# A graph network with two layers on one core: order of the head's loads and of GpSimd's work on h and y0

### Which function is being tuned?

```python
# x: [16,512,256], adj: [16,512,512]; 16 batches, each on its own; f32 throughout
h = relu(layernorm(x))
# L0: hypergraph layer, H = (adj != 0)
def conv(x, W, b):
    Dn, Be = 1/(H @ adj[0]), 1/H.sum(0)
    m = Be * (H.T @ (x @ W.T))
    return Dn * (H @ m) + b
x = x + (conv(layernorm(relu(conv(h, W1, b1))) * gamma + beta, W2, b2) + h)
# L1: scores e from two columns, row-normalised transition, 3 hops
h = relu(layernorm(x))
Xw = h @ Wv + bv
a = adj * exp(leaky_relu((Xw @ aw[:256])[None, :] + (Xw @ aw[256:])[:, None] + ab))
T = a / a.sum(-1)
x = x + relu(h @ Wk[0] + T @ h @ Wk[1] + T @ T @ h @ Wk[2] + sum(bk))
```

### Which lines change?

GpSimd: skip, h_hi and h_lo are made by quarters, right after xin + b2 and ahead of x1's additions; the bias of y0 is added only after the low parts of a. ScalarE: h earlier, between x and relu; y10's copies 2 and 3 between the items of nt and a. Head: the order of loads, W2's means between u and z, W2's scaling by VectorE ahead of z, w1_lo on VectorE, m of batch 0 by rows of h, the sums of adj behind m, fewer filler products.

```diff
-FIRST_WAIT = 45
+FIRST_WAIT = 32
@@ sync: order of loads; w1, gamma, beta, w2 first, then w_row, b2, the rest
-            sp.dma_start(b2_row[:, :], rows(b2, D)).then_inc(ld_b2, 16)
             load_adj(first, 0, 0)
             load_adj(first, 0, 1, adj_late)
-            load_w_row(first, 0)
             sp.dma_start(adjt_sb[:, 0], tiles_of(adjt_tiles, first, 0)).then_inc(ld_at, 16)
             sp.dma_start(w1_f, w1_t.rearrange("(c p) n -> p c n", p=P)).then_inc(ld_w1, 16)
+            sp.dma_start(gam_c[:, :], gamma).then_inc(ld_w2, 16)
+            sp.dma_start(bet_c[:, :], beta).then_inc(ld_w2, 16)
+            sp.dma_start(w2_f, w2_t.rearrange("(c p) n -> p c n", p=P)).then_inc(ld_w2, 16)
+            load_w_row(first, 0)
+            sp.dma_start(b2_row[:, :], rows(b2, D)).then_inc(ld_b2, 16)
@@ gpsimd
-            pool.wait_ge(ld_b2, 16)
+            def h_parts(s):
+                o = 1 - s.par
+                if s.next:
+                    wait(pool, pe_m, at(s, 0))
+                    for t in range(TI):
+                        wait(pool, ac_hf, at(s, 1, t))
+                        wait(pool, po_xb, at(s, 1, t))
+                        pool.tensor_tensor(skip[:, o, t, :], skip[:, o, t, :], h_f[:, t, :],
+                                           ALU.add).then_inc(po_skip, 1)
+                        pool.tensor_scalar(h_hi[:, t, 0:D], h_f[:, t, :], 1.0, 0.0, ALU.mult,
+                                           ALU.add).then_inc(h_hi_made, 1)
+                        wait(pool, h_hi_made, at(s, 1, t))
+                        pool.tensor_tensor(h_lo[:, t, :], h_f[:, t, :], f32(h_hi[:, t, 0:D]),
+                                           ALU.subtract).then_inc(h_lo_made, 1)
...
                         pool.tensor_tensor(skip[:, o, c, :], xin[:, c, :], b2_row[:, :], ALU.add).then_inc(po_xb, 1)
+                if s.k not in (-1, 0):
+                    h_parts(s)
...
-                if s.next and s.k != -1:
-
-                    pool.tensor_scalar(h_hi[:, :, 0:D], h_f[:, :, :], 1.0, 0.0, ALU.mult,
-                                       ALU.add).then_inc(h_hi_made, 4)
-                    wait(pool, h_hi_made, at(s, 1))
-                    pool.tensor_tensor(h_lo[:, :, :], h_f[:, :, :], f32(h_hi[:, :, 0:D]),
-                                       ALU.subtract).then_inc(h_lo_made, 4)
-                if s.next:
-
-                    wait(pool, po_xb, at(s, 1))
-                    pool.tensor_tensor(skip[:, o], skip[:, o], h_f[:, :, :], ALU.add).then_inc(po_skip, 4)
+                if s.k == 0:
+                    h_parts(s)
                 if s.prev:
+                    wait(pool, dv_alo, at(s, -1))
                     for t in range(TI):
                         wait(pool, ac_y10, at(s, -1, t))
                         pool.tensor_tensor(y10[:, t, D:], y10[:, t, D:], bk_row[:, :], ALU.add).then_inc(po_y0, 1)
@@ scalar
                 x_of(0)
                 x_of(1)
-                relu(0)
                 x_of(2)
                 x_of(3)
+                if s.k != 0:
+                    h_of(0)
+                relu(0)
+                if s.k != 0:
+                    h_of(1)
                 relu(1)
+                if s.k != 0:
+                    h_of(2)
                 relu(2)
                 xt_of(0)
                 relu(3)
                 xt_of(1)
...
+                if s.k != 0:
+                    h_of(3)
                 relu_v(0)
                 relu_v(1)
-                if s.k != 0:
-                    h_of(0)
-                    h_of(1)
                 y2_of(0)
-                if s.k != 0:
-                    h_of(2)
...
                 exp(3)
+                nt_hi(2)
                 hi_of_a(1)
-                nt_hi(2)
+                if s.here:
+                    y10_out(2)
                 nt_hi(3)
                 hi_of_a(2)
+                if s.here:
+                    y10_out(3)
                 eps_of_rows()
                 if s.k == 0:
                     for t in range(TI):
                         h_of(t)
-                if s.here:
-                    y10_out(2)
-                    y10_out(3)
                 hi_of_a(3)
@@ tensor
+            def means_of_w2():
+
+                pe.wait_ge(su_rows, 2)
                 for c in range(TH):
                     mm(ps1[:, 0, 0:D], beta_f[:, c, :], w2_f[:, c, :], c == 0, c == TH - 1)
                 for c in range(TH):
-                    mm(ps1[:, 0, D:2 * D], gam_f[:, c, :], w2_f[:, c, :], c == 0, c == TH - 1)
+                    last = mm(ps1[:, 3, 0:D], gam_f[:, c, :], w2_f[:, c, :], c == 0, c == TH - 1)
+                last.then_inc(su_gam, 1)
...
                 if s.k == 0:
                     products_of_weights()
-                    keep_clock_up(ps1[:, 3, :], 28)
...
-                    wait(pe, dv_inc, at(s, 1))
-                    wait(pe, h_lo_made, at(s, 1))
+                    if s.k != -1:
+                        wait(pe, dv_inc, at(s, 1))
+                        wait(pe, h_lo_made, at(s, 1))
+                    if s.k == -1:
+                        for i in range(TI):
+                            pe.wait_ge(dv_inc, i + 1)
+                            for t in range(TI):
+                                pe.wait_ge(h_hi_made, i + 1)
+                                mm(ps0[:, t, 0:D2], inc[:, o, i, col(t)], h_hi[:, i, :], i == 0, False)
+                            for t in range(TI):
+                                pe.wait_ge(h_lo_made, i + 1)
+                                last = mm(ps0[:, t, 0:D], inc[:, o, i, col(t)], h_lo[:, i, :], False, i == TI - 1)
+                                if i == TI - 1:
+                                    last.then_inc(pe_m, 1)
+                        return
@@ vector
                 if s.k == 0:
                     u_lo(0)
                     u_lo(1)
+                    dve.wait_ge(su_gam, 1)
+                    for c in range(TH):
+                        last = dve.scalar_tensor_tensor(w2_f[:, c, :], w2_f[:, c, :], gam_c[:, c:c + 1],
+                                                        ps1[:, 3, 0:D], ALU.mult, ALU.subtract)
+                    last.then_inc(su_w2, 1)
...
-                    sums(0)
-                    sums(1)
-                else:
+                elif s.k != 0:
                     sums(2)
                     stats_x(0, 2)
                     sums(3)
...
+                if s.k == -1:
+                    dve.wait_ge(su_w1hi, 1)
+                    dve.tensor_tensor(w1_lo[:, :, :], w1_f, f32(w1_hi[:, :, :]), ALU.subtract).then_inc(su_w1lo, 1)
                 be_tile(0)
...
                 m_lo(3)
                 if s.k == -1:
+                    for t in range(TI):
+                        sums(t)
+                if s.k == 0:
                     sums(2)
                     sums(3)
+                    for t in range(TI):
+                        stats_x(t, 2)
```

More of the change, by code:

```diff
@@ L199, in build @@
         gam_f = adjt_sb[:, 1, 0, :].rearrange("p (a b) -> p a b", b=P)
-        ld_w1, ld_w = sem("ld_w1"), sem("ld_w")
+        ld_w1, ld_w2, ld_w, su_gam = sem("ld_w1"), sem("ld_w2"), sem("ld_w"), sem("su_gam")
         ld_x, ld_a, ld_at, ld_wr, st_out = (sem(n) for n in ("ld_x", "ld_a", "ld_at", "ld_wr", "st_out"))
@@ L257, in rows @@
             return ap.rearrange("(a n) -> a n", a=1).broadcast_to([P, n])
-        n_w = 14
+        n_w = 11
         block = ctx.enter_context(nc.Block())
@@ L277, in _ @@
                 sp.dma_start(xin[:, c, :], x_t[c]).then_inc(ld_x0[c], 16)
-            sp.dma_start(b2_row[:, :], rows(b2, D)).then_inc(ld_b2, 16)
             load_adj(first, 0, 0)
             load_adj(first, 0, 1, adj_late)
-            load_w_row(first, 0)
             sp.dma_start(adjt_sb[:, 0], tiles_of(adjt_tiles, first, 0)).then_inc(ld_at, 16)
             sp.dma_start(w1_f, w1_t.rearrange("(c p) n -> p c n", p=P)).then_inc(ld_w1, 16)
-            loads = [
-                (w2_f, w2_t.rearrange("(c p) n -> p c n", p=P)),
+            sp.dma_start(gam_c[:, :], gamma).then_inc(ld_w2, 16)
[3 more added lines that the diff above has]
+            sp.dma_start(b2_row[:, :], rows(b2, D)).then_inc(ld_b2, 16)
+            loads = [
+                (b1_row[:, :], rows(b1, HID)),
+                (wv_f, wv_t.rearrange("(c p) n -> p c n", p=P)),
+                (bv_c[:, :], bv),
+                (aw_c[:, :, :], aw),
+                (ab_c[:, :], rows(ab, 1)),
+                (bk_f[:, 0, :], rows(bk[0], D)),
+                (bk_f[:, 1, :], rows(bk[1], D)),
+                (bk_f[:, 2, :], rows(bk[2], D)),
                 (wk_f[:, :, 0:D], wk[2].rearrange("(c p) n -> p c n", p=P)),
@@ L288, in _ @@
                 (wk_f[:, :, D2 + D:WX], wk[0].rearrange("(c p) n -> p c n", p=P)),
[L289 to L298, removed]
             ]
@@ L320, in step @@
                     if s.k == 0:
-                        sp.wait_ge(su_pe, 1)
+                        sp.wait_ge(su_gam, 1)
```

(65 more changed lines are left out.)

### What did one profiled run look like?

How to read it: one execution, slowest core, us unless ns; L and a number is a source line. 1 busy time by engine, 2 the same in 40 slices (tenths; PEclk the granted TensorE clock), 3 DMA queues, 4 the chain that set the end, 5 groups by cost and what they waited for, 6 DMA issues and landing times.

```text
span 888.8 us, 16585 instructions
## 1 busy us (share of the span) xinstructions
PE 838.6 (94%) x5876; PEld 774.4 (87%) x5876; DVE 687.6 (77%) x1726; ACT 476.6 (54%) x1001; POOL 420.2 (47%) x449
## 2 busy tenths in 40 slices
PE   7998999999999899998999989999999989999998
PEld 7787898988989898898989889898988889898887
DVE  6767787778878777887878788787878878786645
ACT  3244648374554827546383654738365473844643
POOL 4454456453455635445553535555353565532220
PEclk9899999999999999999999999999999999999999
DMA  8130301313030131203113130211304022020000
GB/s 282 39 131 1 125 7 49 106 49 107 0 119 35 47 106 47 106 0 116 38 47 106 37 117 0 88 65 47 106 16 137 0 62 92 25 72 1 24 25 24
DMA packets 39808, 57.83 MB, mean 65 GB/s; under 512 B 2529, under 2 KB 20961, under 8 KB 39777
## 3 DMA queue, kind: packets, MB, share of 16 engines
q1 hardware_dynamic: 39776, 57.42, 19.4%
HBM read 49.03 MB, written 8.39 MB: 65 GB/s over the span
## 4 chain that ended last, share of the span: by engine, by line
PE 59%; ACT 13%; DVE 11%; issue 8%; POOL 5%; SPq 2%; DMA 2%; ACTq 0%; DVEq 0%; POOLq 0%
PE ps L637 57%; ACT e_sb L544 5%; DVE e_sb L1094 4%; POOL part_b L412 3%; DVE part_b L1087 2%; ACT y L567 2%; PE ps L734 1%; ACT e_sb L550 1%; ACT p_hi L620 1%; DVE a_lo L1100 1%; SPq L302 1%; ACT part_b L624 1%; DVE st_x L873 1%; ACT part_a L572 1%; DVE hw L881 1%
## 5 line engine op out<-in xcount | busy, mean ns | idle before, releaser
L637 PE MATMUL ps<-w_hi,part_b 128*128 128x256 f32 (+1 forms) x512 | 156.4, 341 | 2.7 <-DVE part_b L900 2.7
L412 POOL TENSOR_TENSOR part_b<-xl,part_b 128x256 fp32r<-128x256 f32 x60 | 57.1, 982 | 161.6 <-ACT part_b L624 161.6
L1094 DVE TENSOR_TENSOR e_sb<-e_sb,adjt_sb 128x512 f32<-128x512 f32 x64 | 89.4, 1396 | 43.7 <-ACT e_sb L550 43.7
L637 PEld LDWEIGHTS ps<-w_hi,part_b 128*128 128x128 f32 x512 | 97.0, 189 | 15.1 <-DVE part_b L900 3.6
L637 PE MATMUL ps<-w_hi,part_a 128*128 128x256 f32 x256 | 74.8, 292 | 32.6 <-ACT y L567 23.4
L379 POOL TENSOR_TENSOR x<-y,x 128x256 f32<-128x256 f32 x45 | 32.6, 738 | 142.3 <-ACT y L489 142.3
L637 PE MATMUL ps<-wk_hi,xt_hi 128*128 128x258 f32 (+1 forms) x256 | 89.3, 349 | 2.3 <-DVE xt_lo L920 1.3
L408 POOL TENSOR_TENSOR y<-y,bk_row 128x256 f32<-128x256 f32 x64 | 67.5, 1074 | 47.4 <-ACT y L567 47.4
L620 ACT ACTIVATE p_hi<-y 128x256 fp32r<-128x256 f32 x64 | 25.6, 418 | 116.0 <-DVE y L1151 116.0
L637 PE MATMUL ps<-wk_hi,xt_lo 128*128 128x258 f32 (+1 forms) x256 | 86.6, 338 | 0.0
L637 PE MATMUL ps<-wk_lo,xt_hi 128*128 128x258 f32 (+1 forms) x256 | 86.6, 338 | 0.0
(11 more groups left out here) (138 smaller groups left out, 2551.6 us busy)
## 6 DMA issues: line engine op xcount, KB each, us to landing
adjt_sb<-in_adj_t SPq DMA_DIRECT2D x16, 1024.0 KB, 5.7
adj_sb<-in_adj SPq DMA_DIRECT2D x31, 512.0 KB, 3.4
xin<-in_x SPq DMA_DIRECT2D x15, 512.0 KB, 4.3
out_dram<-x SPq DMA_DIRECT2D x15, 512.0 KB, 3.2
w_row<-in_adj SPq DMA_DIRECT2D x16, 256.0 KB, 3.6
e_sb<-in_w_t SPq DMA_DIRECT2D x2, 512.0 KB, 9.8
y<-in_wk SPq DMA_DIRECT2D x3, 256.0 KB, 8.4
xin<-in_x SPq DMA_DIRECT2D x4, 128.0 KB, 2.2
```

The source lines that it names most:

```text
L412: pool.tensor_tensor(part_b[:, t, D:], g_f[:, t, :], f32(part_b[:, t, 0:D]), ALU.subtract).then_inc(po_glo, 1)
L637: return pe.matmul(dst, stationary, moving, start=first, stop=last, skip_group_check=True)
L1094: dve.tensor_tensor(e_sb[:, t, :], e_sb[:, t, :], adjt_sb[:, o, t, :], ALU.mult).then_inc(dv_a, 1)
```

### How fast was the old version?

| | us |
|---|---|
| measured, median of 3 | 888.55 |
| profiled execution | 890.62 |
| its span | 888.8 |
| TensorE busy (PE) | 838.6 (94%) |
| VectorE busy (DVE) | 687.6 (77%) |
| ScalarE busy (ACT) | 476.6 (54%) |
| GpSimd busy (POOL) | 420.2 (47%) |

### What was expected?

The prediction took the kernel to be bound by TensorE. From 888.5 us it took off 24 us for the steady part and 7 us for the head, giving 857.5 us, with a range from 849 to 868.

### Did it help?

Run time went down by 2.4%.

The changed kernel takes 867.97 us (866.67 to 868.34), beside 888.9 us for the kernel before in the same session: ratio 0.9761, interval 0.9744 to 0.9778, 20.9 us less. The profiled execution of it took 866.67 us with a span of 864.6 us.

A forecast was written before the change was run, and what follows sets the result against it.

The forecast's parts named there:

- Steady part: Scores' stretch of each steady step: TensorE's two waits before y's second and third product, 2.24 us a step, would go.
- The size of the steady part: VectorE's chain would still end 0.3 to 0.5 us behind TensorE, leaving 1.8 us a step, 24 us in 13.5 steps.
- Head up to y of step 0: Start of the kernel: u starts some 3.5 us earlier, 28 filler products of 6.62 us go; 7 us in all.
- Head after it: Rest of the head: the 7 us were counted for the head in all, with no loss taken off.
- The sums of adj moved behind m: Step 0: the moved sums come back on the path of x1, so nothing more was counted there.
- The fillers: Head: the 28 filler products, 6.62 us, hid a chain over W2's low part and GpSimd's root to nb_x.
- The way to the other side: h on GpSimd holds up z, relu and y10's copies over 2.3 us a step, head gains nothing: 890 us; slower 0.02.

### Why was the prediction right in direction and range, and where it missed?

The forecast was 857.5 us (849 to 868), made of 24 us gained in the steady part and 7 us in the head. The kernel took 867.97 us, a gain of 20.9 us and not 31. It lies 0.03 us inside the upper edge of the range, so that it lies inside at all is luck. The steady part came out as said; the head, forecast as a gain, was a loss.

(In a step TensorE does the products u, z, y2, y, g, m and o in this order, m for the next batch; nt is the transposed hidden layer that y reads; x1 is the input of layer 1, h the normalised input of layer 0. The head is everything up to the transposes of x in step 2, where the 13 steady steps begin.)

- **Steady part: right, and the main cause of the outcome.** It was said that two waits of TensorE ahead of its second and third product of y, 2.24 us a step, come from VectorE's product of e and adj, slowed by GpSimd's work on h and y0 in the same stretch, and from ScalarE's copies in line behind it. Measured: VectorE's product fell from 1,396 to 685 ns in the mean, the listed waits from 29.1 to 1.1 us, a step from 52.38 to 50.42 us, 25.5 us in 13 steps. With GpSimd's h and y0 put back alone the kernel took 885.3 us, and the product 1,366 ns again: 17.3 us of the gain is GpSimd's placement. With the order of ScalarE's copies put back alone it took 873.55 us (5.6 us), with both 893.01 us (25.0 us).
- **How it happens.** VectorE's product reads two tiles of SBUF, and with GpSimd's work put back it took 2.36 us beside the low part of h and 1.83 us beside the skip addition, 0.69 us without them; an operation of the same size with one input in PSUM took 0.69 us beside the same addition. The product is held until GpSimd's operation ends: in the kernel before, from 100 to 800 us, all 39 products of e and adj that took over 1.1 us ended 0.54 to 0.56 us after a GpSimd operation did. The Trainium skill, "SBUF — State Buffer", section "Who interferes with whom", says that a VectorE instruction with two SBUF inputs contends with a GpSimd instruction that reads SBUF; by that rule the one slows and the other doesn't, and the traces agree.
- **The size of the steady part: right by two errors that cancel.** VectorE's chain was put 0.3 to 0.5 us behind TensorE after the change; measured are two stops of about 0.36 us each, and the y stretch of 6.55 us is 0.83 us over four unhindered tiles (4 x 1.43 us). But the stretch before, 8.45 us, was 2.73 us over them, and not only the 2.24 us of the listed waits. So a step gained 1.96 us instead of 1.8. Nor was TensorE idle in y alone: its 32 products of o took 4.10 us from their start to u in the mean step before the change and 4.06 after it, where 3.73 were enough in some steps.
- **Head up to y of step 0: the sum right, its parts not.** u, put 3.5 us earlier, came 6.2 us earlier: the products of m ahead of it began 3.4 us sooner (11.25 instead of 14.69), and the wait for m's low part fell from 3.97 to 1.22 us. Beyond u only 1.2 us more were gained up to y, where 3.5 had been counted, since in place of the 28 filler products (6.62 us) TensorE now waits 5.16 us. Together that is 7.4 us beside a forecast of 7.
- **Head after it: wrong, and this is the step that failed.** The 7 us at y of step 0 were taken as the gain of the whole head. They were lost again: GpSimd makes wk_lo, the low part of layer 1's weights (3.2 us), for y2 of step 1, and the change puts it behind h's twelve operations, which was in the diff and was not followed. TensorE waited 6.83 us there. With wk_lo put ahead of h's parts the wait was 1.25 us and the kernel took 861.12 us: 6.85 us back. The head then gains 3.7 us at step 2, still not 7.
- **The sums of adj moved behind m: wrong by about 2 us.** It was said that they come back on the path of x1, and nothing was counted for it. They, and the statistics of x, now stand ahead of x1 in step 0 (60.14 to 62.80 on VectorE); x1 began 3.7 us earlier than before (62.80 instead of 66.53) where u of step 1 came 6.2 us earlier, and TensorE's wait for the low part of u in step 1 went from 1.84 to 3.80 us. This is read from the timelines; no run put the sums back.
- **The fillers: half right.** They did hide a chain, as said, but they also kept the clock. Without them TensorE waited 5.16 us ahead of y in step 0, and its granted clock from 42 to 46 us was 0.50, the lower level of 1.2 GHz, where before the change it was 1.00. With 20 fillers in that wait it was 1.00 again. g of step 0 came 5.1 us earlier, not 7.4. The Trainium skill, "TensorE: Matmul & The Clock Gate", section "What's actually happening", says that TensorE's clock is halved after it was idle; the trace agrees. How much of this reaches the end was not settled: with the fillers, and wk_lo ahead, the kernel took 859.53 us beside 861.12 without, inside the scatter.
- **The way to the other side**, h on GpSimd holding up z and relu, did not occur: VectorE's z tiles and statistics stayed at 0.75 and 0.69 us beside h's parts, and in a steady step the first product of y starts 14.19 us after the transposes of x in both kernels.

The head as changed is a loss, then: with the steady part undone and the new head kept the kernel took 893.01 us, 3.6 us more than before. The steady part pays for it.

### What carries over to other kernels?

Where two engines contend, move the work of the one with slack off the stretch in which the other sets the pace: here GpSimd's 6.1 us of h and 4.4 us of y0 a step were never what TensorE waited for by name, and their place was worth 1.3 us a step (17.3 / 13). When an operation is moved ahead in one engine's queue, list what now stands behind it and who waits for that, in every step that differs from the steady one: first and last steps have work of their own. A gain at one landmark of the head is only worth what is left of it at the first steady step.

### What did the runs show of the hardware that was not expected?

VectorE's smallest operation was held until GpSimd's long one ended. In the changed head VectorE's operation on 128x4 elements, two inputs in SBUF, took 2.15 us beside GpSimd's w2_lo, as VectorE's and GpSimd's timelines show:

```profile
28.15 2.15 DVE L1020 SCALAR_TENSOR_TENSOR dn_t<-dn_t 128x4 f32<-128x4 f32 x1
...
27.91 2.38 POOL L377 TENSOR_TENSOR w_lo<-e_sb,w_hi 128x1024 fp32r<-128x1024 f32 x1
```

It ended at 30.30, with GpSimd's operation at 30.29; in a steady step the same line takes 0.17 us. The tiny operation stands on the way to the first tile of z, and all of z's evictions came after it. So a long GpSimd operation that reads SBUF can hold the smallest one of VectorE to its end. A short one held VectorE less: with the bias of y0 alone put back, one of its additions of 0.73 us stretched VectorE's low part of a from 0.68 to 1.02 us.

A wait of 1.1 us a step, taken in by putting ScalarE's order back, cost only 0.33 us a step: two other stops of about 0.36 us fell away under it, and 0.3 us came back in the products of o. The total of one row in the list of waits is not what removing it gives: here 14.3 us in 13 steps lengthened those steps by 4.2 us (794.40 - 134.70 against 655.48). The list can also leave stops out: of the changed kernel's two stops in y, 0.7 us a step, it shows next to nothing.
